# Attention rounds of eight key tiles instead of four, with the other work regrouped at their ends

### Which function is being tuned?

```python
for i in range(L):
    qkv = h @ W_qkv[i]
    q, k, val = jnp.split(qkv, 3, axis=-1)
    ...
    kr = (r @ W_r[i]).reshape(s_len, H, DH)
    AC = jnp.einsum('bqhd,bkhd->bhqk', q + u, k)
    BD = jnp.einsum('bqhd,khd->bhqk', q + v, kr)
    prob = jax.nn.softmax((AC + BD) * inv_sqrt_d, axis=-1)
    vec = jnp.einsum('bhqk,bkhd->bqhd', prob, val).reshape(b, s_len, H * DH)
    h = layer_norm(h + vec @ W_o[i], ln1_g[i], ln1_b[i])
    ff = jax.nn.relu(h @ W_ff1[i] + b_ff1[i]) @ W_ff2[i] + b_ff2[i]
    h = layer_norm(ff, ln2_g[i], ln2_b[i])
```

### What does the change do?

A unit has two rounds of eight key tiles, one for each half. Eight buffers of probabilities are kept instead of four. To make room, the maximum reduction writes its products over the PSUM bank that it reads (the three junk buffers are gone), the staging of the values holds two tiles of 512 columns instead of 1024, the block of zeros is one column that is broadcast, and the last norm's tokens lie in the value slots. The maxima are computed eight pairs ahead instead of eleven. The work at the ends of rounds is listed anew for two rounds a unit: it can be put before, between and behind the projections, a score bank may serve twice in one end, and each use waits until the bank's last use is done. The first square of the norm follows its copy directly.

```diff
-FIRST_MAX = 11
+FIRST_MAX = 8
...
-        probs = sb("probs", [128, 4, 2, HALF])
+        probs = sb("probs", [128, 8, 2, HALF])
...
-        st_val = sb("st_val", [128, 2, SEQ])
+        st_val = sb("st_val", [128, 2, HALF])
...
-            at = [4 * r + i + FIRST_MAX for i in range(4)]
+            at = [8 * r + i + FIRST_MAX for i in range(8)]
...
+            mid = [[], [], []]
             if n + 1 < UNITS:
-                out += [("proj", 4 * (n + 1) + o) for o in ((0, 1), (2,), (3,), ())[r]]
+                for at, o in (((0, 0), (1, 1), (2, 2)), ((1, 3),))[r]:
+                    mid[at].append(("proj", 4 * (n + 1) + o))
+            if r == 1 and n:
+                mid[0].append(("op", 2 * n - 2))
+                mid[2].append(("op", 2 * n - 1))
...
+            out = more[0] + mid[0] + more[1] + mid[1] + more[2] + mid[2] + more[3]
             if r == 0 and n:
                 out.append(("sum", n - 1))
...
-            return [(4 - len(out) + i, *use) for i, use in enumerate(out)]
+            return [((4 - len(out) + i) % 4, *use) for i, use in enumerate(out)]
...
-            def weighted_values(n, r):
-                half, s = r // 2, n % 2
-                if r % 2 == 0:
-                    need(pe, pv_ev, 2 * n + half)
-                if r < 2:
-                    pe.wait_ge(v_in[s][r], 16 * (n // 2 + 1))
-                for i in range(4):
-                    step = 4 * r + i
-                    kt = step % 8
-                    pe.wait_ge(exp_done, 16 * n + step + 1)
+            def weighted_values(n, half):
+                s = n % 2
+                need(pe, pv_ev, 2 * n + half)
+                for kt in range(8):
+                    if half == 0 and kt % 4 == 0:
+                        pe.wait_ge(v_in[s][kt // 4], 16 * (n // 2 + 1))
+                    pe.wait_ge(exp_done, 16 * n + 8 * half + kt + 1)
...
-            chunks = []
+            held = {}
             for n in range(UNITS):
-                for r in range(4):
+                for r in range(2):
                     pairs = pairs_of(n, r)
                     if pairs:
                         max_pair(*pairs[0])
-                    for i in range(4):
-                        for where, kind, k in chunks:
-                            if i < 2 and where in (2 * i, 2 * i + 1):
-                                pe.wait_ge(*freed(kind, k))
-                        scores(n, 4 * r + i)
+                    for i in range(8):
+                        for where in (2 * i, 2 * i + 1):
+                            if where in held:
+                                pe.wait_ge(*freed(*held.pop(where)))
+                        scores(n, 8 * r + i)
                         if 0 < i < len(pairs):
                             max_pair(*pairs[i])
                     weighted_values(n, r)
-                    chunks = chunks_of(n, r)
-                    for where, kind, k in chunks:
+                    for where, kind, k in chunks_of(n, r):
+                        if where in held:
+                            pe.wait_ge(*freed(*held[where]))
                         end_of_round(kind, k, bank[where])
+                        held[where] = kind, k
...
                 for h in range(2):
-                    nc.vector.tensor_tensor_reduce(junk[:, (at + h) % 3, :], mxp[:, (at + h) % 3, :], c_all[:, h, c * HALF:(c + 1) * HALF],
+                    nc.vector.tensor_tensor_reduce(mxp[:, (at + h) % 3, :], mxp[:, (at + h) % 3, :], c_all[:, h, c * HALF:(c + 1) * HALF],
...
-            def head0_sums(n, r):
-                half = r // 2
-                for i in (2, 3):
-                    step = 4 * r + i
+            def head0_sums(n, half):
+                for i in range(2 if (n, half) == (UNITS - 1, 1) else 4, 8):
+                    step = 8 * half + i
...
-                for r in range(4):
+                for r in range(2):
                     pairs = pairs_of(n, r)
-                    for m, t in pairs[:2]:
+                    for m, t in pairs[:4]:
                         max_reduce(m, t)
                     if r == 1 and n:
                         reciprocals(n - 1)
-                    for m, t in pairs[2:]:
+                    for m, t in pairs[4:]:
                         max_reduce(m, t)
                     head0_sums(n, r)
```

More of the change, by code:

```diff
@@ L14 @@
 LAST = STAGES - 1
-FIRST_MAX = 11
[L21 to L31, removed]
+FIRST_MAX = 8
+POST = {(1, 0): ([("lc", 0), ("lc", 1)], [], [], [("lw", 0), ("lw", 1)]),
+        (2, 0): ([], [], [], [("f1", 0), ("f1", 1), ("f1", 2)]),
+        (2, 1): ([], [], [], [("f1", i) for i in range(3, 8)]),
+        (3, 0): ([("f2", 0)], [], [("lc", 2)], [("lw", 2)]),
+        (3, 1): ([("f2", 1)], [], [("lc", 3)], []),
+        (4, 0): ([], [], [], [("lw", 3)])}
+VALUES = {(5, 1): (2, 2), (6, 0): (0, 2), (6, 1): (2, 2), (7, 0): (0, 2), (7, 1): (2, 2)}
+NORM = {"root": [3, 3, 7, 9], "check": [3, 3, 7, 9], "scale": [3, 3, 7, 9],
+        "correct": [4, 4, 8, 10], "rescale": [4, 4, 8, 10], "finish": [4, 4, 8, 10]}
+SPLIT_V = [(2, 1), (3, 0), (4, 0), (4, 1)]
 M2, PV = 4, 5
@@ L69, in build @@
         ones = sb("ones", [128, 128])
-        zeros = sb("zeros", [128, HALF])
+        zeros = sb("zeros", [128, 1])
         hT = sb("hT", [D, BATCH, SEQ])
@@ L90, in build @@
         c_all = sb("c_all", [128, 2, SEQ])
-        junk = sb("junk", [128, 3, HALF])
         v_slot = sb("v_slot", [128, 2, KT, 128])
@@ L106, in build @@
         wv_lo = sb("wv_lo", [D, SEQ], f32r)
-        st_val = sb("st_val", [128, 2, SEQ])
+        st_val = sb("st_val", [128, 2, HALF])
         hid = sb("hid", [128, 4, SEQ])
-        xtok = sb("xtok", [128, 2, 4, 128])
         bst = sb("bst", [128, 2, 4, 6])
@@ L146, in build @@
         cmp_b = gate_b[0][:, 1024:2048].rearrange("p (t e j) -> p t e j", t=16, e=EXPERTS)
+        xtok = v_slot[:, :, 0:4, :]
         du, c_w, c_r = spare[0], (c_all[:, 0, :], c_all[:, 1, :]), spare[1]
@@ L155, in build @@
         n_x, n_y, n_c, n_v = (lambda half, f=f: hid[:, f, half * HALF:(half + 1) * HALF] for f in range(4))
-        st_x, st_g = st_val[:, 0, :], st_val[:, 1, :]
+        st_x, st_g = wv_raw[:, :], raw(wv_hi[:, :])
         sc = ctx.enter_context(nc.psum_tensor("sc", [128, 4, HALF], f32))
@@ L228, in chunks_of @@
             s, p = n // PAIRS, n % PAIRS
-            extra = []
+            more = [[], [], [], []]
             if s:
                 H = 4 + 4 * (s - 1)
-                for kind, i in POST.get((p, r), []):
-                    extra.append((kind, {"lc": H + i - 4, "lw": H + i - 4, "f1": 8 * (s - 1) + i, "f2": 2 * (s - 1) + i}[kind]))
+                for at, uses in enumerate(POST.get((p, r), [])):
+                    for kind, i in uses:
+                        more[at].append((kind, {"lc": H + i - 4, "lw": H + i - 4, "f1": 8 * (s - 1) + i, "f2": 2 * (s - 1) + i}[kind]))
             if s < LAST and (p, r) in VALUES:
-                extra += [("v", 16 * (s + 1) + i) for i in range(*VALUES[p, r])]
-            out = []
-            if n + 1 < UNITS:
-                out += [("proj", 4 * (n + 1) + o) for o in ((0, 1), (2,), (3,), ())[r]]
+                first = 16 * (s + 1) + sum(sum(VALUES[k]) for k in VALUES if k < (p, r))
+                front, behind = VALUES[p, r]
+                more[0] += [("v", first + i) for i in range(front)]
+                more[3] += [("v", first + front + i) for i in range(behind)]
+            mid = [[], [], []]
+            if n + 1 < UNITS:
+                for at, o in (((0, 0), (1, 1), (2, 2)), ((1, 3),))[r]:
[3 more added lines that the diff above has]
+                mid[2].append(("op", 2 * n - 1))
+            if r == 1 and n + 1 == UNITS:
+                mid[1].append(("last", 0))
+            out = more[0] + mid[0] + more[1] + mid[1] + more[2] + mid[2] + more[3]
             if r == 0 and n:
                 out.append(("sum", n - 1))
[L241 to L247, removed]
-            return [(4 - len(out) + i, *use) for i, use in enumerate(out)]
+            return [((4 - len(out) + i) % 4, *use) for i, use in enumerate(out)]
         def freed(kind, i):
@@ L257, in norm_steps @@
         def norm_steps(n, r, step):
-            s, at = n // PAIRS, 4 * (n % PAIRS) + r
+            s, at = n // PAIRS, 2 * (n % PAIRS) + r
             return [4 * (s - 1) + k for k in range(4) if s and at == NORM[step][k]]
@@ L267, in build @@
         H_END = 4 + 4 * LAST
-        TAIL = [(0, "last", 1), (M2, "t", H_END), (2, "op", 2 * UNITS - 1), (3, "t", H_END + 1),
+        TAIL = [(1, "op", 2 * UNITS - 2), (0, "last", 1), (M2, "t", H_END), (2, "op", 2 * UNITS - 1), (3, "t", H_END + 1),
                 (0, "b", H_END), (1, "f1", 8 * LAST), (2, "f1", 8 * LAST + 1), (3, "f1", 8 * LAST + 2), (PV, "f1", 8 * LAST + 3), (M2, "b", H_END + 1),
@@ L355, in load_v @@
                 ts = slice(4 * part, 4 * part + 4)
-                need(sp, pv_done, 4 * (m - 1))
+                need(sp, pv_done, 2 * (m - 1))
```

(108 more changed lines are left out.)

### What did one profiled run look like?

How to read it: one execution, slowest core, us unless ns; L and a number is a source line. 1 busy time by engine, 2 the same in 40 slices (tenths; PEclk the granted TensorE clock), 3 DMA queues, 4 the chain that set the end, 5 groups by cost and what they waited for, 6 DMA issues and landing times.

```text
span 3356.1 us, 53379 instructions
## 1 busy us (share of the span) xinstructions
PE 3243.7 (97%) x17904; PEld 1816.7 (54%) x17904; DVE 2545.3 (76%) x5573; ACT 1758.6 (52%) x2230; POOL 2276.9 (68%) x1681
## 2 busy tenths in 40 slices
PE   5999999999999999999999999999999999999997
PEld 4675555555555555555555555555555555555553
DVE  6887887776877767776777768777777767777785
ACT  4784444455554555455554554555544555555543
POOL 3225776677767767777767767677767767677773
PEclk9999999999999999999999999999999999999998
DMA  2223222221232112221222222321122212322120
GB/s 92 83 68 110 57 57 70 82 62 41 51 94 64 46 45 82 79 57 45 57 85 69 50 51 66 88 61 47 47 82 76 50 47 69 87 64 57 41 64 17
DMA packets 334238, 214.76 MB, mean 64 GB/s; under 512 B 178500, under 2 KB 278980, under 8 KB 332932
## 3 DMA queue, kind: packets, MB, share of 16 engines
q1 hardware_dynamic: 324460, 176.73, 20.9%
q10 hardware_dynamic: 9504, 34.61, 2.6%
HBM read 173.16 MB, written 37.02 MB: 63 GB/s over the span
## 4 chain that ended last, share of the span: by engine, by line
PE 82%; ACT 8%; DVE 5%; issue 2%; POOL 1%; DMA 0%; SPq 0%; ACTq 0%; POOLq 0%; DVEq 0%
PE pv L604 26%; PE sc L590 24%; PE mxp L574 8%; PE sc L551 8%; ACT probs L901 5%; PE sc L629 4%; PE sc L636 2%; PE sc L612 2%; PE sc L643 2%; PE sc L562 1%; PE sc L563 1%; PE sc L564 1%; PE sc L666 1%; PE sc L661 1%; DVE k_lo L1064 1%
## 5 line engine op out<-in xcount | busy, mean ns | idle before, releaser
L1246 POOL TENSOR_TENSOR acc<-acc,probs 128x512 f32<-128x512 f32 x1024 | 1440.0, 1412 | 491.4 <-ACT probs L901 387.2
L1094 DVE CUSTOM_DVE_ANT_0 junk<-mxp,c_all 128x512 f32<-128x512 f32 x2048 | 1328.0, 688 | 336.2 <-PE mxp L574 328.8
L901 ACT ACTIVATE probs<-sc 128x1024 f32<-128x1024 f32 x1024 | 1029.1, 1026 | 430.1 <-PE sc L590 346.5
L604 PE MATMUL pv<-probs,v_slot 128*64 128x512 f32 x4096 | 935.4, 598 | 0.0
L1123 DVE TENSOR_TENSOR acc<-acc,probs 128x512 f32<-128x512 f32 x512 | 700.5, 1368 | 64.0 <-POOL acc L1239 25.8
L1239 POOL TENSOR_TENSOR acc<-probs 128x512 f32<-128x512 f32 x256 | 324.4, 1289 | 330.3 <-ACT probs L901 330.3
L604 PEld LDWEIGHTS pv<-probs,v_slot 128*64 128x64 f32 x4096 | 271.3, 136 | 502.0 <-issue 488.5
L574 PE MATMUL mxp<-k_hi,q_hi 64*128 64x512 f32 x2048 | 486.0, 433 | 1.3 <-issue 1.3
L590 PE MATMUL sc<-q_hi,k_hi 64*128 64x512 f32 x2048 | 444.2, 421 | 37.9 <-DVE k_lo L1081 15.8
L590 PE MATMUL sc<-q_row,k_row 64*128 64x512 f32 x2048 | 412.9, 390 | 0.3 <-DMA q_row<-m_hi 0.3
L590 PE MATMUL sc<-q_hi,k_lo 64*128 64x512 f32 x2048 | 412.0, 391 | 0.0
(11 more groups left out here) (201 smaller groups left out, 3333.2 us busy)
## 6 DMA issues: line engine op xcount, KB each, us to landing
c_all<-c_scratch SPq DMA_DIRECT2D x128, 512.0 KB, 4.3
v_scratch<-st_val ACTq DMA_DIRECT2D x64, 512.0 KB, 2.7
v_slot<-v_scratch SPq DMA_DIRECT2D x128, 256.0 KB, 3.4
rb<-reciprocal_scratch SPq DMA_DIRECT2D x126, 256.0 KB, 4.1
q_row<-m_hi SPq DMA_DIRECT2D x1024, 0.5 KB, 2.0
w_raw<-in_W_qkv SPq DMA_DIRECT2D x64, 128.0 KB, 2.8
hid<-route_scratch SPq DMA_DIRECT2D x8, 1024.0 KB, 6.7
w_raw<-in_W_r SPq DMA_DIRECT2D x64, 64.0 KB, 2.7
```

What stands on the lines that cost most here:

```text
L604: last = nc.tensor.matmul(pv[64 * h:64 * h + 64, :], v_slot[:, s, kt, 64 * h:64 * h + 64], probs[:, i, h, :], start=(kt == 0), stop=(kt == 7))
L901: nc.scalar.activation(probs[:, step % 4, :, :], sc[:, r:r + 2, :], ACT.Exp, scale=SCALE).then_inc(exp_done, 1)
L1094: nc.vector.tensor_tensor_reduce(junk[:, (at + h) % 3, :], mxp[:, (at + h) % 3, :], c_all[:, h, c * HALF:(c + 1) * HALF], -1.0, 3.0e38, AL ...
L1246: nc.gpsimd.tensor_tensor(acc[:, n % 2, half, h, :], acc[:, n % 2, half, h, :], probs[:, i, h, :], ALU.add).then_inc(add_done[half][h], 1)
```

### How fast was the old version?

| what | before |
|---|---|
| time, median of 3 runs | 3358.9 us (3357.46 to 3358.94) |
| profiled execution: its own time, its span | 3357.85 us, 3356.1 us |
| TensorE busy | 3243.7 us, 97% |
| VectorE busy | 2545.3 us, 76% |
| ScalarE busy | 1758.6 us, 52% |
| GpSimd busy | 2276.9 us, 68% |
| chain that ended last | TensorE 82%, ScalarE 8%, VectorE 5% |
| granted TensorE clock, mean | 0.995 |
| store of a value tile, issue to landing | 2.7 us |

### What did the forecast say?

The prediction took TensorE, 97% busy, to bound the kernel. About 100 us from fewer openings, cut to 25 by VectorE, plus 20 at round ends, less 10 for the first value stores, gave 3322 us, range 3260 to 3380.

### What happened to the run time?

New time over old: 0.9921, so faster.

The changed kernel takes 3330.48 us (median of 4 runs, 3328.98 to 3331.89), beside 3358.18 us (3356.83 to 3358.94) for the kernel before in the same comparison: ratio 0.9921, 95% interval 0.9907 to 0.9935, so 28 us less. The profiled execution has a span of 3329.9 us.

The account below looks back on a forecast made before the run.

Parts of the forecast that it names:

- A pair of reductions takes 1.27 us and TensorE leads by one and a half pairs, so the long rounds are held from about the fourth pair.: Scores of long rounds: VectorE takes 1.27 us a pair and frees a bank near 9.9 us, where TensorE wants it at 9.3.
- The reduction that writes over its own PSUM bank I take at its old length.: Maximum reductions on VectorE: writing products back into PSUM was assumed to add no time.
- the strongest way to a slower kernel: Write into PSUM: 0.06 us more a reduction, 1.39 us a pair, kernel near 3400 us; chance of slower 0.24.
- The scores of a round of eight take 10.4 us, so 25 us are gained.: Scores: values start at 10.4 us instead of 9.83 because of VectorE, leaving 0.2 us a round, 25 us in all.
- five pairs 6.35 us: Scores of a round of eight: VectorE takes 5 x 1.27 us before it begins the second to last pair.
- the 9.83 that the prediction gave them without VectorE: Scores of eight tiles in a row: 5.31 plus four times 1.13 us, against 10.62 for two rounds of four.
- the 100 that the prediction started from: Scores, before losses to VectorE: paying opening and turn once saves 0.79 us twice a unit, about 100 us in all.
- Fewer waits at round ends may give another 20 us.: Round ends: projections, norms and feed forward keep their matmuls, and fewer waits may save 20 us.
- The smaller staging buffers put perhaps 10 us on the first value stores.: First value stores: smaller staging adds perhaps 10 us, by the 2.7 us that a store takes to land.

### Why was the prediction right, and which terms were off?

The forecast was 3322 us (3260 to 3380), faster; 3330.5 was measured. The direction and the main mechanism held: fewer boundaries between rounds save time, and VectorE takes most of it back in the longer rounds. That the total came within 9 us is luck. The forecast added 25 us won in the scores and 20 at the round ends, less 10 for the first value stores; measured were 24 us lost in the scores, 55 won in the values and ends, nothing at the start and 5 lost in the tail. Two terms were off by more than the whole gain of 28 us, on opposite sides.

**The main cause.** Halving the number of rounds takes away 128 openings, 128 turns into the values and 126 round ends, and VectorE takes most of that back in the longer rounds. With VectorE relieved in both kernels (each maximum reduction over 256 of 512 columns) rounds of four took 3317.6 us and rounds of eight 3240.2: the change as a whole is worth 77 us, of which the traces put 34 into the scores and 49 into values and ends, with a tail 7 longer. VectorE holds the changed kernel by 90 us (3330.5 against 3240.2) and held the old one by about 40; those 50 us more, off the 77, leave the measured 28.

**A pair of reductions takes 1.27 us and TensorE leads by one and a half pairs, so the long rounds are held from about the fourth pair.** Right in kind. In the changed kernel TensorE's steps go from 1.14 us (to the fourth pair) to 1.25 and then 1.35 us, VectorE's own pace, and the weight loads' wait for reductions rose from 13.3 to 173.6 us. The 1.27 was read from one short pair; the median in the old kernel is 1.29. VectorE is busy 81% of the span; its average does not show this, since its idle time lies in other stretches of the round. The Trainium skill, Perfetto Trace Analysis, section "Optimizing Scalar/DVE Operations", has the case of Vector or Scalar engines that are not saturated and still cause bubbles on others; this trace agrees, with 81% busy.

**"The reduction that writes over its own PSUM bank I take at its old length."** This step failed. The reduction takes 715 ns instead of 688 and its accumulator read 142 instead of 83; a pair takes 1.35 us instead of 1.29. Shown two ways: the old kernel with this write alone took 3376.2 us, 0.52% over its own time; the changed kernel with the products in SBUF for 35 of 64 units took 3315.9, and there a pair took 1.29 us and a round's scores 10.5 us, against 10.84 to 10.92 in the other units of the same execution. The prediction had named a price for this write as the strongest way to a slower kernel, at 0.06 us a reduction; it came to about 0.03. The Trainium skill, VectorE: DVE Perf Modes, section on the TRN2 errata, prices VectorE from PSUM to SBUF at 120 cycles and one per element; an estimate from that row for 512 elements at 0.96 GHz is 658 ns. Measured here, with the products in SBUF, were 688.

**The scores of a round of eight take 10.4 us, so 25 us are gained.** Mis-sized: the median is 10.84 us, against 10.58 for two rounds of four, and the scores lose 24 us, 49 worse than forecast. The write above is the larger part: with the products in SBUF the scores of 35 units fell by 19 us, which makes an estimate of 35 us for all 64. The rest lies in the other steps of VectorE. The forecast gave five pairs 6.35 us; in the round read after the change they took 6.97, with the write in each, one pair of 1.48 us, as long as TensorE's own step there, and one of 1.45 us with the reciprocals in between. The turn into the values, 0.74 us instead of 0.49, adds nothing to this: the second matmul of the last pair waits for its bank, and the values follow 0.43 us behind it in both kernels.

The comparison was also off on its other side: the short rounds were not free of VectorE, as the prediction took them to be. Relieved, their scores fall from 5.29 to 5.15 us, and the kernel before by about 40 us. Eight tiles relieved took 9.97 us, near the 9.83 that the prediction gave them without VectorE, but two relieved rounds of four took 10.30, not 10.62. So fewer openings are worth 34 us in the scores and not the 100 that the prediction started from.

**"Fewer waits at round ends may give another 20 us."** Under-sized, and for the wrong reason: the values and ends gave 55 us (19.2 and 35.7 in the stretch sums), and it is mostly not waits. An end takes longer than its matmuls by 0.26 us in the mean, before and after (67.1 us over 253 ends, 33.1 over 127, against 0.233 us for each short matmul, 0.429 for each half of a float32 one and 0.9 for the sums); the cost is per end, and there are half as many. What recurs at each is the change of the matmul's tile shape, about 0.2 us, described below. The values of eight tiles take 7.02 us, where two times four took 7.17. Only about 5 us are waits that went: seven of 0.7 us, where the feed forward stood for the norm.

**The smaller staging buffers put perhaps 10 us on the first value stores.** Wrong place. The start takes 280.9 us as before. The buffers show later, where a stage's last units compute the next values: ScalarE waits 38.1 us there for stores to land, and TensorE 8.8 us for the late copies. That this comes from the smaller buffers is read from the trace, not tried alone. The tail is 4.8 us longer; there TensorE now waits 3.2 us for the input of an output projection that stands before the last sums. What that wait alone costs was not tried.

### What carries over to other kernels?

Before an engine's work is packed into longer runs, compare the paces inside the run, not the shares of the span: a helper at 76% that needs 1.29 us a step against 1.13 costs little for as long as its buffers let the leader run ahead (40 us in rounds of four), and then sets the pace (90 us in rounds of eight). What fewer rounds save is a fixed price for each boundary, so count the boundaries and read that price from the trace; what longer rounds cost grows with their length. A buffer that is freed by writing results elsewhere can have a price of its own, as the write back into PSUM had here, and it should be read from one run before it is put on the engine that sets the pace.

### What did the hardware show that was not expected?

- VectorE's write of 512 float32 products over the PSUM bank that it reads, instead of into SBUF, costs 26 ns in the reduction (688 to 714) and 58 ns in the accumulator read (83 to 141), some 0.06 us for a pair when the pairs follow each other closely (1.29 to 1.35), in rounds of four and of eight alike.
- TensorE pays about 0.2 us when the tile shape of its matmuls changes, as the starts show it: the last matmul of the old shape takes 0.09 us longer (the last half of a float32 output projection 0.522 us to the next start instead of 0.429), the first of the new one 0.11. In the timeline of the changed kernel, at a round's end:

```profile
1504.47 0.50 PE L554 MATMUL sc<-h_hi,w_hi 128*128 128x512 f32 x1
1504.81 0.40 PE L554 MATMUL sc<-h_lo,w_hi 128*128 128x512 f32 x1
1505.05 0.40 PE L554 MATMUL sc<-h_hi,w_lo 128*128 128x512 f32 x1
```

  The first after the values takes 0.34 us to the next start, the second 0.24. Between float32 and the rounded float32 form at the same shape no such step is seen: a projection's last matmul before an output projection takes 0.231 us to the next start, like any other.
- A wait that ends at the very moment its buffer is needed still costs 0.11 us: in rounds of eight with VectorE relieved, score matmuls whose weight load waited for an exponential started on time, and the next ones 0.34 us later instead of 0.23 (the 1.13 and 1.26 us steps).
